# Gather products of the attention layer, run part by part over the groups of a half, with a wait per part

## The chip, the cores and the metric

One Trainium2 chip, one core. The metric is the device time of one execution in microseconds (us). TensorE (PE, with its weight loads as PEld), VectorE (DVE), ScalarE (ACT), GpSimd (POOL) and SyncE (SP) each run their own queue of instructions and wait for each other on semaphores.

## The reference, cut to what matters

The program is six layers on a residual of 2 x 512 rows of 256: feed-forward, attention, feed-forward, and then feed-forward, a state-space mixer, feed-forward. The change lies in the attention, whose keys and queries have one number per head and position. Each of the 128 heads uses only the 32 largest and the 32 smallest keys:

```python
k_idx = jnp.argsort(keys, axis=-1)
v_sorted = jnp.take_along_axis(v, k_idx[..., None], axis=2)
top_vals = v_sorted[:, :, -k:, :]
bot_vals = v_sorted[:, :, :k, :]
attn_top = jax.nn.softmax(q[..., None] * top_keys[:, :, None, :], axis=-1)
attn_bot = jax.nn.softmax(q[..., None] * bot_keys[:, :, None, :], axis=-1)
out = q_pos * out_top + (1.0 - q_pos) * out_bot
```

So the values of 2 x 32 chosen positions must be gathered for each head, in float32 accuracy.

## The kernel before, in words

Everything is written out by hand. One list of steps (`schedule()`) gives the order of the work, and each engine walks it and takes the steps that concern it. Semaphores say when an operand is ready; `begin` waits until a PSUM bank is free, `done` lets the last matmul of a tile raise the bank's semaphore.

The attention runs in four sets n = 0 to 3 (two batches of two half-sets of 64 heads, top and bottom side by side on the 128 partitions). For each set DVE finds the 32 keys and their positions, and splits a position into a low part b (32 values) and a high part a (16 values). The low part becomes one-hot rows, laid by ScalarE and four DMAs of SyncE into `OHB`, block-diagonal over four quadrants of 32 partitions (semaphore `onehot_in`).

The values of the set, transposed by DVE in blocks of 32 into `VB`, are split into three bf16 parts whose sum is the float32 number: ScalarE casts `VB` to part 0 (L1005, `vb_ready`), POOL subtracts it (L729), ScalarE casts the rest to part 1 (L1005, `vb_ready` again), POOL subtracts that into part 2 (L731, `v3_ready`). `vb_ready` thus stands at 2n + 1 and 2n + 2 when parts 0 and 1 of set n are there, and `v3_ready` at n + 1 when part 2 is.

The gather (`gather(n, i)`, matmuls at L1574) is done in two halves, i = 0 into bank 6 and i = 1 into bank 7. A half has 16 groups g. A group's stationary operand is 128x128 one-hots, its moving operand 32 columns of one part of V, and its result 32 columns of the bank, summed over the three parts: 48 matmuls per half, 384 in the kernel. Then DVE picks the right one of 16 columns by the high part (`pick_values`, L1271), once both halves are there, and builds the operand of the weighing.

Around the gathers PE runs the scores of four heads' rows (L1595, one matmul per quadrant), whose exponentials ScalarE takes (L933), the weighing (L1607), the transposes of the sums (L1617), the projections (L1516) and transposed queries (L1525). In the list, both halves of set 0 stand together, as do those of set 2; those of sets 1 and 3 have scores and weighing between them. ScalarE's cast of the next set's part 0 waits for the last matmul of the second half.

Of the kernel before, what the change touches and what calls it, by code (L numbers as in the profile page):

```python
# [349 lines left out]
def program(nc, x, cst, gu_idx, down_idx, lut, w_ug, w_dn, su_ug, su_dp, ws_ug, ws_dp,  # L350
# [7 lines left out]
    with ctx:  # L358
# [11 lines left out]
        def sem(name):  # L370
            return ctx.enter_context(nc.semaphore(name))
# [188 lines left out]
        vb_ready = sem("vb_ready")  # L560
        v_rest_ready = sem("v_rest_ready")
        v3_ready = sem("v3_ready")
# [925 lines left out]
        def _(pe):  # L1488
            def begin(*name):

                i, n = USES[name]
                if n > 1:
                    pe.wait_ge(bank_free[i], n - 1)
                return bank[i]

            def done(ins, *name):
                ins.then_inc(bank_full[USES[name][0]], 1)
# [65 lines left out]
            def gather(n, i):  # L1563

                if i == 0:
                    pe.wait_ge(onehot_in, 64 * (n + 1))
                    pe.wait_ge(v3_ready, n + 1)
                v3 = [v.rearrange("p (c a g) -> p c a g", c=2, a=16) for v in V3]
                ohb = OHB.rearrange("p (k j g) -> p g (k j)", g=G32, k=4)
                dst = begin("gat", n, i)  # L1570
                for g in range(16):
                    gg = 16 * i + g
                    for k in range(3):
                        ins = nc.tensor.matmul(dst[:, g * 32:(g + 1) * 32], ohb[:, gg],  # L1574
                                               v3[k][:, :, :, gg], start=(k == 0), stop=(k == 2))
                done(ins, "gat", n, i)

            def reorder(n):
# [76 lines left out]
            for kind, *at in SCHEDULE:  # L1655
                if kind == "front":
                    front(*at)
                elif kind == "foldug":

                    i = at[0]  # L1660
                    c, n = i // 4, i % 4
                    if i == 0:
                        pe.wait_ge(wug_in, 32)
                    dst = begin("foldug", i)
                    for k in range(KD):
                        ins = nc.tensor.matmul(dst[:, :], NHAD if (c and k) else HAD, WUGRAW[k][:, n * 512:(n + 1) * 512],  # L1666
                                               start=(k == 0), stop=(k == KD - 1))
                    done(ins, "foldug", i)
                elif kind == "folddn":

                    i = at[0]
                    if i == 0:
                        pe.wait_ge(wdn_in, 32)
                    dst = begin("folddn", i)
                    done(nc.tensor.matmul(dst[:, :], HAD, WDN[:, 2 * i:2 * i + 2, :].rearrange("p m n -> p (m n)"),
                                          start=True, stop=True), "folddn", i)
# [6 lines left out]
                elif kind == "qt":  # L1683
                    queries(*at)
                elif kind == "gather":
                    gather(*at)
                elif kind == "perm":
                    reorder(*at)
# [6 lines left out]
                elif kind == "oT":  # L1695
                    b = at[0]
                    pe.wait_ge(oh_ready, SETS * (b + 1))
                    for k in range(2):
                        dst = begin("oT", b, k)
                        for t in range(T):  # L1700
                            ins = nc.tensor.transpose(dst[:, t * P:(t + 1) * P], OH[:, t * D + k * P:t * D + (k + 1) * P], IDENT)
                        done(ins, "oT", b, k)
                elif kind == "conv":
                    b, c = at
                    dst = begin("conv", b, c)
                    for k in range(KD):
                        ins = nc.tensor.matmul(dst[:, :], WIN[:, k, DI + c * P:DI + (c + 1) * P], XT[b][:, k, :],  # L1707
                                               start=(k == 0), stop=(k == KD - 1))
                    done(ins, "conv", b, c)
                elif kind == "dt":  # L1710
# [4 lines left out]
                    dst = begin("dt", b)  # L1715
                    for t in range(T):
                        for k in range(KD):
                            ins = nc.tensor.matmul(dst[:, t * NH:(t + 1) * NH], XT[b][:, k, t * P:(t + 1) * P],
                                                   WIN[:, k, DI + CONVC:DI + CONVC + NH], start=(k == 0), stop=(k == KD - 1))
                    done(ins, "dt", b)  # L1720
                elif kind == "z":
                    b, t = at
                    dst = begin("z", b, t)
                    for k in range(KD):
                        ins = nc.tensor.matmul(dst[:, :], XT[b][:, k, t * P:(t + 1) * P], WIN[:, k, 0:DI],  # L1725
                                               start=(k == 0), stop=(k == KD - 1))
                    done(ins, "z", b, t)
                elif kind == "G":
                    b = at[0]
                    pe.wait_ge(xc_ready, CT * (b + 1))  # L1730
                    dst = begin("G", b)
                    for t in range(T):
                        ts = slice(t * P, (t + 1) * P)
                        ins = nc.tensor.matmul(dst[:, ts], XC[:, 4, ts], XC[:, 5, ts], start=True, stop=True)
                    done(ins, "G", b)
                    dst = begin("BT", b)
                    for t in range(T):
                        ts = slice(t * P, (t + 1) * P)
                        ins = nc.tensor.transpose(dst[:, ts], XC[:, 4, ts], IDENT)
                    done(ins, "BT", b)  # L1740
                elif kind == "xt":
                    b, t = at
                    dst = begin("xt", b, t)
                    for c in range(4):
                        ins = nc.tensor.transpose(dst[:, c * P:(c + 1) * P], XC[:, c, t * P:(t + 1) * P], IDENT)
                    done(ins, "xt", b, t)
                elif kind == "cum":

                    b, i = at
# [3 lines left out]
                    dst = begin("cum", b, i)  # L1753
                    for j in range(2 * i, min(2 * i + 2, NCUM)):
                        col = C_CUM + j * P
                        ins = nc.tensor.matmul(dst[:, (j - 2 * i) * T * NH:(j - 2 * i + 1) * T * NH], CST[:, col:col + P], DTA,
                                               start=True, stop=True)
                    done(ins, "cum", b, i)
                elif kind == "lev":
                    b, t, lv = at  # L1760
                    copied(pe, "G", b)
                    dst = begin("lev", b, t, lv)
                    if lv:
                        n = WLIST.index(("lev", b, t, lv))
                        pe.wait_ge(w_ready, n + 1)
                    done(nc.tensor.matmul(dst[:, :], GM4[:, t, lv, :], W[n % WBUFS] if lv else XDT[b][:, t, :],  # L1766
                                          start=(t == 0 and lv == LEVELS - 1), stop=True, skip_group_check=True), "lev", b, t, lv)
                elif kind == "off":

                    b, t = at  # L1770
                    dst = begin("off", b, t)
                    copied(pe, "st", b, t - 1)
                    done(nc.tensor.matmul(dst[:, :], XC[:, 5, t * P:(t + 1) * P], ST[b][(t - 1) % 2],
                                          start=True, stop=True, skip_group_check=True), "off", b, t)
                elif kind == "st":
                    b, t = at
                    n = WLIST.index(("st", b, t))
                    copied(pe, "BT", b)
                    dst = begin("st", b, t)
                    pe.wait_ge(w_ready, n + 1)  # L1780
                    done(nc.tensor.matmul(dst[:, :], BT[b][:, t * P:(t + 1) * P], W[n % WBUFS], start=True, stop=True), "st", b, t)
                elif kind == "yT":
                    b, t = at
                    wait_yg(pe, b, t)
                    dst = begin("yT", b, t)
                    for c in range(4):
                        ins = nc.tensor.transpose(dst[:, c * P:(c + 1) * P], XTOK[:, t, c * P:(c + 1) * P], IDENT)
# [60 lines left out]
```

## Time and profile before

| | us |
|---|---|
| median of 3 runs | 633.53 |
| lowest and highest | 630.69, 635.12 |
| profiled execution, its own time | 629.77 |
| its span, first to last instruction | 628.0 |
| PE busy | 560.2 |
| DVE busy | 392.1 |
| ACT busy | 211.6 |
| POOL busy | 188.0 |

All sums are made against the profiled execution, which lies 0.6% below the median. "Busy" of PE counts matmuls that overlap in the pipeline, so it is not a share of peak. A line such as L1574 is the line of the kernel as printed above. Where two stretches of the chain touch, nothing was waited for between them.

### The profile page before, as it was taken

How to read it: one execution, taken by the hardware profiler on the slowest of the kernel's cores; microseconds unless marked ns; L12 is line 12 of the kernel's file. 1: busy time of each engine (PE TensorE's matmuls, PEld its weight loads, DVE VectorE, ACT ScalarE, POOL GpSimd, SP SyncE). 2: the span in 40 equal slices, each digit the busy share in tenths (PEclk: the TensorE clock that was granted, in tenths of full speed). 3: DMA queues.
4: the chain of work that ended last, by engine and by line, in shares of the span. 5: the costliest groups of instructions: out<-in, count | busy, mean ns of one | idle time of the engine just before them, and what ended most of it. 6: DMA issues, size and time to landing. Idle time of an engine off the chain costs nothing.

```text
span 628.0 us, 7000 instructions
## 1 busy us (share of the span) xinstructions
PE 560.2 (89%) x2476; PEld 359.7 (57%) x2476; DVE 392.1 (62%) x715; ACT 211.6 (34%) x365; POOL 188.0 (30%) x177
## 2 busy tenths in 40 slices
PE   0789899969999988999999999978866997999997
PEld 0334347526574544867788866744323644578886
DVE  7978995897894483345561385365897667553220
ACT  0332120666556457212461255401224511221220
POOL 1100004033126223307532064437360754710000
PEclk9999999977885689999999999998998998999999
DMA  8600100000000000000200000000000000000000
GB/s 325 215 0 1 50 1 1 1 18 18 1 18 18 1 1 2 0 2 0 89 0 1 2 1 1 0 0 1 1 0 1 1 2 0 1 1 1 33 2 33
DMA packets 7106, 13.18 MB, mean 21 GB/s; under 512 B 2032, under 2 KB 5152, under 8 KB 6560
## 3 DMA queue, kind: packets, MB, share of 16 engines
q1 hardware_dynamic: 4480, 7.43, 3.6%
q10 hardware_dynamic: 2592, 5.30, 2.3%
q8 instruction: 20, 0.33, 0.2%
q14 instruction: 14, 0.11, 0.1%
HBM read 10.64 MB, written 1.05 MB: 19 GB/s over the span
## 4 chain that ended last, share of the span: by engine, by line
PE 71%; DVE 16%; ACT 6%; issue 4%; POOL 2%; DMA 0%; DVEq 0%; SPq 0%; POOLq 0%; ACTq 0%
PE bank L1560 21%; PE bank L1649 19%; PE bank L1766 5%; PE bank L1574 4%; PE bank L1595 4%; PE bank L1707 2%; DVE U L1116 2%; PE bank L1725 2%; PE bank L1607 2%; PE bank L1516 2%; DVE U L1123 2%; DVE U L1446 1%; PE bank L1505 1%; PE bank L1666 1%; DVE XH L1156 1%
## 5 line engine op out<-in xcount | busy, mean ns | idle before, releaser
L780 POOL TENSOR_TENSOR U<-HT,U 128x512 f32<-128x512 f32 x54 | 59.5, 1124 | 76.1 <-DVE HT L1466 34.0
L1766 PE MATMUL bank<-U 128*128 128x512 f32 x96 | 49.9, 626 | 14.1 <-DVE bank L1379 6.3
L1649 PE MATMUL bank<-WDN,HT 128*128 128x256 f32 x256 | 56.6, 379 | 0.0
L1560 PE MATMUL bank<-XTH,WUGH 128*128 128x512 f32 x128 | 55.5, 434 | 0.0
L1311 DVE SCALAR_TENSOR_TENSOR HT<-bank,WSUG,SG 128x512 f32<-128x512 f32 x32 | 23.9, 751 | 48.4 <-PE bank L1560 39.7
L1649 PEld LDWEIGHTS bank<-WDN,HT 128*128 128x128 f32 x256 | 48.5, 190 | 7.9 <-issue 1.4
L1379 DVE TENSOR_TENSOR bank<-bank,U 128x512 f32<-128x512 f32 x54 | 37.6, 698 | 24.4 <-PE bank L1766 20.8
L1560 PE MATMUL bank<-XTL,WUGH 128*128 128x512 f32 x128 | 50.4, 394 | 0.0
L1560 PE MATMUL bank<-XTH,WUGL 128*128 128x512 f32 x128 | 50.3, 393 | 0.0
L794 POOL TENSOR_TENSOR RSTD<-VEPS,NHALF 128x4 f32<-128x4 f32 x12 | 14.0, 1166 | 111.5 <-DVE VEPS L1145 111.5
L1560 PE MATMUL bank<-XT,WGHOST 128*128 128x512 f32 (+1 forms) x96 | 43.0, 596 | 4.7 <-DVE WGHOST L1128 2.1
L922 ACT ACTIVATE SG<-bank,WSUG 128x512 f32<-128x512 f32 x32 | 22.0, 686 | 71.2 <-PE bank L1560 66.8
L1649 PE MATMUL bank<-WGHOST,HT 128*128 128x256 f32 (+1 forms) x192 | 44.6, 386 | 1.1 <-DVE HT L1307 1.1
L1649 PEld LDWEIGHTS bank<-WGHOST,HT 128*128 128x128 f32 (+1 forms) x192 | 35.2, 189 | 10.7 <-issue 6.3
L1766 PEld LDWEIGHTS bank<-U 128*128 128x128 f32 x96 | 17.6, 197 | 38.3 <-issue 30.9
L1201 DVE SCALAR_TENSOR_TENSOR X<-bank,X 128x512 f32<-128x512 f32 x20 | 13.8, 690 | 40.6 <-PE bank L1649 40.5
L1595 PE MATMUL bank<-U 32*128 32x512 f32 x128 | 31.6, 862 | 4.3 <-ACT U L902 3.3
L1307 DVE TENSOR_TENSOR HT<-bank,SG 128x512 f32<-128x512 f32 (+1 forms) x24 | 16.4, 687 | 29.6 <-PE bank L1560 23.5
L1560 PEld LDWEIGHTS bank<-XT,WGHOST 128*128 128x128 f32 (+1 forms) x96 | 16.7, 179 | 31.1 <-issue 25.7
L918 ACT ACTIVATE SG<-bank 128x512 f32<-128x512 f32 (+1 forms) x24 | 14.3, 598 | 57.3 <-PE bank L1560 53.6
L1505 PE MATMUL bank<-CST,XH 128*128 128x128 f32 x96 | 14.2, 296 | 21.2 <-DVE XH L1156 21.2
L1574 PEld LDWEIGHTS bank<-U 128*128 128x128 bf16 x384 | 26.4, 159 | 6.5 <-issue 6.5
(210 smaller groups left out, 1106.8 us busy)
## 6 DMA issues: line engine op xcount, KB each, us to landing
U<-in_w_ug ACTq DMA_DIRECT2D x2, 1024.0 KB, 11.2
U<-in_w_in SPq DMA_DIRECT2D x1, 1344.0 KB, 5.6
U<-in_gu_idx SPq DMA_DIRECT2D x1, 1120.0 KB, 8.8
X<-in_x SPq DMA_DIRECT2D x2, 512.0 KB, 10.5
WDN<-in_w_dn ACTq DMA_DIRECT2D x2, 512.0 KB, 13.9
U<-HT SPq DMA_DIRECT2D x16, 64.0 KB, 2.0
CST<-in_cst ACTq DMA_DIRECT2D x1, 892.0 KB, 11.2
U<-in_down_idx SPq DMA_DIRECT2D x1, 640.0 KB, 19.5
```

The source lines that it names most:

```text
L780: nc.gpsimd.tensor_tensor(W[n % WBUFS].rearrange("p (h c) -> p h c", c=HP), xd, ft.unsqueeze(2).to_broadcast([P, NH, HP]), ALU.mult).then_ ...
L918: ins = nc.scalar.activation(SG[u % 2][0:rows, :], src[0:rows, :], ACT.Silu)
L922: ins = nc.scalar.activation(SG[u % 2][:, :], src[:, :], ACT.Silu, scale=WSUG16[:, M1 + m:M1 + m + 1])
L1307: ins = nc.vector.tensor_tensor(HT[b][0:rows, m, :], src[0:rows, :], SG[u % 2][0:rows, :], ALU.mult)
L1311: ins = nc.vector.scalar_tensor_tensor(HT[b][:, m, :], src[:, :], WSUG16[:, m:m + 1], SG[u % 2][:, :], ALU.mult, ALU.mult)
L1379: nc.vector.tensor_tensor(heads(src[:, :]), heads(src[:, :]), spread(FQ, lv - 1, t), ALU.mult).then_inc(freed, 1)
L1505: ins = nc.tensor.transpose(dst[:, t * P:(t + 1) * P], XH[:, t, k * P:(k + 1) * P], IDENT)
L1560: ins = nc.tensor.matmul(dst[0:rows, :], w, xt, start=(t == 0), stop=(t == len(terms) - 1))
L1574: ins = nc.tensor.matmul(dst[:, g * 32:(g + 1) * 32], ohb[:, gg], v3[k][:, :, :, gg], start=(k == 0), stop=(k == 2))
L1595: done(nc.tensor.matmul(dst[:, :], AW[n % 2][heads, i * P:(i + 1) * P], QS[b][s][heads, :], start=True, stop=True), "arg", n, i, quad)
L1649: ins = nc.tensor.matmul(dst[:, i * D:(i + 1) * D], lhs(2 * j + i), rhs, start=(m == 0 and i == 0), stop=(m == last and i == 1), skip_grou ...
L1766: done(nc.tensor.matmul(dst[:, :], GM4[:, t, lv, :], W[n % WBUFS] if lv else XDT[b][:, t, :], start=(t == 0 and lv == LEVELS - 1), stop=Tr ...
```

## The change

The loop over the three parts of V moves outside that over the 16 groups. In the first half of a set, a wait stands ahead of each part: for part 0 and part 1 on ScalarE's casts, for part 2 on POOL's subtraction. Before, one wait for part 2 stood ahead of everything. The start flag is set on the first matmul of the bank alone and the stop flag on the last one, where before each group of 32 columns had its own.

```diff
--- before.py
+++ after.py
@@ -1564,15 +1564,18 @@
 
                 if i == 0:
                     pe.wait_ge(onehot_in, 64 * (n + 1))
-                    pe.wait_ge(v3_ready, n + 1)
                 v3 = [v.rearrange("p (c a g) -> p c a g", c=2, a=16) for v in V3]
                 ohb = OHB.rearrange("p (k j g) -> p g (k j)", g=G32, k=4)
                 dst = begin("gat", n, i)
-                for g in range(16):
-                    gg = 16 * i + g
-                    for k in range(3):
-                        ins = nc.tensor.matmul(dst[:, g * 32:(g + 1) * 32], ohb[:, gg],
-                                               v3[k][:, :, :, gg], start=(k == 0), stop=(k == 2))
+                for k in range(3):
+                    if i == 0 and k < 2:
+                        pe.wait_ge(vb_ready, 2 * n + k + 1)
+                    elif i == 0:
+                        pe.wait_ge(v3_ready, n + 1)
+                    for g in range(16):
+                        gg = 16 * i + g
+                        ins = nc.tensor.matmul(dst[:, g * 32:(g + 1) * 32], ohb[:, gg], v3[k][:, :, :, gg],
+                                               start=(k == 0 and g == 0), stop=(k == 2 and g == 15), skip_group_check=True)
                 done(ins, "gat", n, i)
 
             def reorder(n):
```

The other engines' queues have the same instructions in the same order. On PE, where both halves of set 0 stand (bank 6 is the first half, bank 7 the second; lines of the changed kernel are three higher behind the change), the queue before reads:

```order
L1516 MATMUL bank2<-XT1,U 128x512 [waits bank_free2,bank_free5,bank_free4]
L1516 MATMUL bank2<-XT1,U 128x512
L1574 MATMUL bank6<-U 128x32 [waits bank_free6,v3_ready,onehot_in]
L1574 MATMUL bank6<-U 128x32 x47
L1574 MATMUL bank7<-U 128x32 [waits bank_free7]
L1574 MATMUL bank7<-U 128x32 x47
L1516 MATMUL bank3<-XT1,U 128x512 [waits bank_free3,bank_free5,bank_free4]
L1516 MATMUL bank3<-XT1,U 128x512
```

and of the changed kernel:

```order
L1516 MATMUL bank2<-XT1,U 128x512 [waits bank_free2,bank_free5,bank_free4]
L1516 MATMUL bank2<-XT1,U 128x512
L1577 MATMUL bank6<-U 128x32 [waits vb_ready,bank_free6,onehot_in]
L1577 MATMUL bank6<-U 128x32 x15
L1577 MATMUL bank6<-U 128x32 [waits vb_ready]
L1577 MATMUL bank6<-U 128x32 x15
L1577 MATMUL bank6<-U 128x32 [waits v3_ready]
L1577 MATMUL bank6<-U 128x32 x15
L1577 MATMUL bank7<-U 128x32 [waits bank_free7]
L1577 MATMUL bank7<-U 128x32 x47
L1516 MATMUL bank3<-XT1,U 128x512 [waits bank_free3,bank_free5,bank_free4]
L1516 MATMUL bank3<-XT1,U 128x512
```

The three passes of 16 matmuls of the first half are now apart, with a wait ahead of each; the second half has no new wait. In set 3, where scores (L1595) and weighing (L1607) of the set before stand ahead of the first half, PE's queue before is:

```order
L1607 MATMUL bank4<-HT1,U 32x512 [waits bank_free3,bank_free2,bank_free4,bank_free1,bank_free0]
L1607 MATMUL bank4<-HT1,U 32x512 x3
L1574 MATMUL bank6<-U 128x32 [waits bank_free6,v3_ready,onehot_in]
L1574 MATMUL bank6<-U 128x32 x47
L1595 MATMUL bank0<-U 128x512 [waits bank_free0,bank_free3,aw_ready]
L1595 MATMUL bank1<-U 128x512 [waits bank_free1]
```

and of the changed kernel (the same lines are L1598 and L1610 there):

```order
L1610 MATMUL bank4<-HT1,U 32x512 [waits bank_free3,bank_free2,bank_free4,bank_free1,bank_free0]
L1610 MATMUL bank4<-HT1,U 32x512 x3
L1577 MATMUL bank6<-U 128x32 [waits vb_ready,bank_free6,onehot_in]
L1577 MATMUL bank6<-U 128x32 x15
L1577 MATMUL bank6<-U 128x32 [waits vb_ready]
L1577 MATMUL bank6<-U 128x32 x15
L1577 MATMUL bank6<-U 128x32 [waits v3_ready]
L1577 MATMUL bank6<-U 128x32 x15
L1598 MATMUL bank0<-U 128x512 [waits bank_free0,bank_free3,aw_ready]
L1598 MATMUL bank1<-U 128x512 [waits bank_free1]
```

The place of the half between weighing and scores is the same; two waits have come into it.

## Rows read from the trace of the kernel before

**Rows 1.** The page, busy time (share of the span) and instructions of each engine.

```profile
PE 560.2 (89%) x2476; PEld 359.7 (57%) x2476; DVE 392.1 (62%) x715; ACT 211.6 (34%) x365; POOL 188.0 (30%) x177
```

**Rows 2.** The page, the chain that ended last, by engine and by line.

```profile
PE 71%; DVE 16%; ACT 6%; issue 4%; POOL 2%; DMA 0%; DVEq 0%; SPq 0%; POOLq 0%; ACTq 0%
PE bank L1560 21%; PE bank L1649 19%; PE bank L1766 5%; PE bank L1574 4%; PE bank L1595 4%; PE bank L1707 2%; DVE U L1116 2%; PE bank L1725 2%; PE bank L1607 2%; PE bank L1516 2%; DVE U L1123 2%; DVE U L1446 1%; PE bank L1505 1%; PE bank L1666 1%; DVE XH L1156 1%
```

**Rows 3.** Waits of PE, 130 to 215 us: total us, times, longest; first, last.

```profile
PE bank L1595 <- ACT U L902: 3.3, 2, 2.4
...
PE bank L1617 <- ACT U L1012: 0.6, 1, 0.6
```

**Rows 4.** Line L1574; durations in ns are minimum, median and maximum.

```profile
L1574 PEld LDWEIGHTS bank<-U x384: 135/156/187, 141.1 to 207.5; 128*128 128x128 bf16 x192
L1574 PE MATMUL bank<-U x384: 231/256/272, 142.0 to 207.6; 128*128 128x32 bf16 x192
...
  issue: 6.5, 7
```

**Rows 5.** The chain in order of time: start us, us, what; attention stage.

```profile
142.19 6.14 PE bank L1574 x96
...
156.93 1.78 PE bank L1525 x16
...
160.78 3.54 PE bank L1574 x48
...
165.39 1.00 PE bank L1607 x8
166.39 2.89 PE bank L1574 x48
...
181.37 6.92 PE bank L1574 x96
...
195.53 1.86 PE bank L1607 x8
197.40 3.55 PE bank L1574 x48
...
204.29 3.54 PE bank L1574 x48
```

**Rows 6.** Timeline of ACT and POOL (start us, us, what): V's parts, sets 0, 3.

```profile
136.77 2.13 POOL L731 TENSOR_TENSOR U<-HT,U 128x1024 bf16<-128x1024 f32 x1 [3.29 <-ACT U L1005]
...
188.39 1.06 ACT L1005 ACTIVATE U<-HT 128x1024 bf16<-128x1024 f32 x1 [6.28 <-PE bank L1574]
...
193.75 1.09 ACT L1005 ACTIVATE U<-HT 128x1024 bf16<-128x1024 f32 x1
...
194.92 2.13 POOL L731 TENSOR_TENSOR U<-HT,U 128x1024 bf16<-128x1024 f32 x1 [3.26 <-ACT U L1005]
```

**Rows 7.** SyncE's queue, the one-hot DMAs: set 3's issues; time to landing.

```profile
191.49 2.41 SPq L639 DMA_DIRECT2D U<-HT  x4
...
DMA to landing us min/median/max: 2.0/2.0/2.0
```

**Rows 8.** Three stretches of L1574: length, busy of PE and PEld, PEclk, DMA.

```profile
160.70:164.30 3.60, 3.59 (x48) 3.46 (x48) 1.00 0.00 0
166.30:169.20 2.90, 2.88 (x48) 2.84 (x48) 1.00 0.02 6
197.30:200.90 3.60, 3.57 (x48) 3.46 (x48) 0.50 0.00 0
```

**Rows 9.** Timeline, four consecutive narrow windows from 143.0 us, first matmul of each.

```profile
142.79 0.40 PE L1574 MATMUL bank<-U 128*128 128x32 bf16 x4
142.85 0.40 PE L1574 MATMUL bank<-U 128*128 128x32 bf16 x4
142.91 0.40 PE L1574 MATMUL bank<-U 128*128 128x32 bf16 x4
142.96 0.40 PE L1574 MATMUL bank<-U 128*128 128x32 bf16 x4
```

## The prediction, made before the changed kernel ran

> **What bounds the kernel now.** I read the page first. TensorE is busy in 560.2 of 628.0 us [rows 1], and the chain that ended last lies on PE for 71% of the span, with the gather products (L1574) at 4% [rows 2]. So the lines that change do lie on the path: whatever they gain or lose in pace is gained or lost by the kernel. What is not yet said is whether anything waits there. For that I read the waits of PE between 130 and 215 us, the attention stage. Four entries make 7.4 us, from 3.3 down to 0.6, every one ended by ScalarE, and none stands at L1574 [rows 3]. The line's own view agrees: its matmuls waited for nobody; only the weight loads show idle time, 6.5 us in 7 stretches, put down to "issue", while matmuls of the work ahead still ran [rows 4]. Last I followed the chain in time. There the reader is to see pieces that touch: the weighing at 165.39 takes 1.00 and ends at 166.39, where the 48 matmuls of one half start; the one at 195.53 takes 1.86, and the next half starts at 197.40 [rows 5]. PE came to every gather late, with its operands already there.
>
> How long they had been there: the third part of V is ready when POOL's subtraction (L731) ends, in the first of the four sets (set 0) at 136.77 + 2.13 = 138.90 and in the last (set 3) at 194.92 + 2.13 = 197.05 us [rows 6]. On the chain their gathers begin at 142.19 and 197.40 [rows 5]. The slack is 3.3 and 0.35 us; the two sets between have more than either. The one-hot DMAs land 2.0 us after their issue, and the last four of them are issued from 191.49 to 193.90, so they are in by some 195.9 [rows 7]. PE's own predecessor is what ends last, also where it is tightest.
>
> **The change part by part.** *The earlier start.* The wait for the third part moves behind the first 32 of 48 matmuls. In set 3, the tightest, the first part is ready at 189.45 (188.39 + 1.06) and the second at 194.84 (193.75 + 1.09) [rows 6], but PE is bound until 197.40 [rows 5]. Gain: 0. It buys cover only: 32 matmuls at 3.55/48 us are 2.37 us [rows 5], so POOL could now be 2.7 us later (0.35 + 2.37) before PE stops. Nobody is later or earlier for it either: the next set's cast on ACT and the picking on DVE wait for the last matmul of a half, which stays the 48th.
>
> *The pace of the matmuls.* The number stays: 384 matmuls and 384 weight loads of the same shapes. The gathers take 6.14 + 3.54 + 2.89 + 6.92 + 3.55 + 3.54 = 26.58 us of the chain, 69.2 ns each [rows 5]. Two paces occur in the old order: 2.89/48 = 60 ns in one half, 3.55/48 = 74 ns in most. The granted clock does not part them: 1.00 (2.4 GHz) both in the fast half at 166.3 and in the slow one at 160.7, and 0.50 (1.2 GHz) in the equally slow one at 197.3 [rows 8]. What would the new order change? Every matmul now has a new stationary operand and a new region of the bank, where before only one in three had. If either cost something, every third gap would stick out. In the fast stretch four matmuls in a row start at 142.79, 142.85, 142.91 and 142.96 [rows 9], 60, 60 and 50 ns apart at a resolution of 10: the three together 170 ns, and no gap among them can be above 70. So I take the pace as it is: 0. The bounds: all halves fast, 8 x 2.89 = 23.12, a gain of 3.5 us; all slow, 8 x 3.55 = 28.40, a loss of 1.8 us.
>
> *The waits.* Before, a set has the waits for V and for the one-hots at its first matmul; now two more stand behind the 16th and 32nd, eight in the kernel, all long fulfilled when PE comes there. The nearest row is the wait for the second bank in the middle of the two double stretches: 96 matmuls with it take 6.92 us, against 2 x 3.55 = 7.10 for two single halves [rows 5]. No price is visible, so 0. The upper end: if no weight load can run ahead of a wait, one load and one matmul stand one after the other, 156 + 256 ns in place of a pace of 72 [rows 4], 0.34 us each, eight times 2.7 us. Below nothing it cannot go.
>
> *The flags.* One start and one stop per bank in place of 16 of each are bits of instructions that run anyway: 0, with no end of its own.
>
> *What the next stage sees.* If PE moved by a us or two, the half-clock stretches could lie otherwise. One weighing takes 1.00 us at the full clock and 1.86 at the half one [rows 5], and the scores ahead of each have the same columns to stream; one such pair in or out of a slow stretch is, by twice 0.86, some 1.7 us either way. Taken: 0.
>
> Sum: 629.77 (span 628.0 and 1.8 around it) + 0 = 629.77. The profiled execution is 0.6% under the median of the three runs, 633.53, and their spread is 630.69 to 635.12. Without a change I forecast the median, **633.5 us**.
>
> **The rivals.**
> 1. *No change*, as above. Chance 0.78. Speaks for it: no wait at the line, touching pieces, level gaps.
> 2. *The pace improves.* Three accumulations in a row into one region could be what makes most halves run at 74 ns. Then all run at 60: 633.5 - 3.5 = 630.0 us. For it: the slow pace is not explained by the clock. Against it: the fast halves have the same three accumulations. Chance 0.08, and within 1%.
> 3. *The new waits cost, and the slow pace spreads.* 2.7 + 1.8 = 4.5 us: 638.0 us, still within 1%. Chance 0.08.
> 4. *Slower: repeated weights were cheap.* The place is the weight load ahead of each gather matmul. If the second and third load of the same one-hots are cheaper than the first, the old order paid for 128 and the new one pays for 384. The price by the nearest row, where every matmul has its own full load, though of f32: the transposed queries, 16 in 1.78 us, 111 ns each [rows 5]; it is an upper end. 384 x (111 - 69) = 16.1 us: 649.6 us. It decides from 6.3/384 = 16.4 ns on, that is above a mean pace of 85.6 ns. Against it: all 384 loads are in the trace, from 135 to 187 ns [rows 4], so none was left out, and the first of three shows no longer gap [rows 9]. Chance 0.03. The Trainium skill has the rule behind this rival ("TensorE: Matmul & The Clock Gate", Step-by-step: what each phase is for): weights typically stay in place over many matmuls, so that one load serves them all, and a loop that changes them each time gives that up. By that rule the sum would be the 649.6 us of this rival; the trace disagrees for this kernel, with as many loads as matmuls.
> 5. *Faster by over 1%.* It needs a wait that this trace lacks: were POOL's last part late in ordinary executions by more than here, the gain would be that lateness, at most 2.37 us per set. Four sets at the full 2.37 make 9.5 us, 624.0 us, but three of them have over 3 us of slack, and the fourth 0.35. Chance 0.03.
>
> That the change does not do what it says can be left out: the listing of PE's queue shows the passes and the waits between them.
>
> **How the numbers follow.** About 1% (6.3 us) is what a measurement of this kernel can tell from no change. Cases 1 to 3 lie within it with 0.94, less a little for what I don't see: same 0.91. Faster 0.04 (case 5 and some of what is unseen), slower 0.05 (case 4 and the same). The range reaches from case 2 less a little run-to-run spread, 629.5, to nearly case 3, 637.5; it leaves out the cases 4 and 5 and the far end of 3.
>
> **What would show it.** In the changed kernel's trace: no wait before the gather line and its first matmul still touching the end of the weighing ahead of it (right: the start was not bound); 384 loads and 384 matmuls, 24 to 28 us in the chain together (right: the pace); no gap above some 0.1 us after the 16th and 32nd matmul (right: the waits are free). Wrong would be a mean pace above 85 ns, a wait for POOL or ACT at the line, or one half after another at 60 ns, which would make case 2 true.

## The result: 0.46% faster, and the profile after

| | before | the change |
|---|---|---|
| median, executions | 633.16 us, 20 | 629.61 us, 20 |
| lowest and highest | 629.87, 635.12 | 627.86, 634.15 |
| ratio to before | | 0.9954, 95% interval 0.9937 to 0.9971 |
| profiled execution, its span | 629.77, 628.0 us | 629.00, 627.2 us |

The gain is 3.6 us. That is under the 1% set as the bound for "no change", and inside the forecast range, but the interval leaves no doubt that it is there; the forecast had put its centre at no gain at all, and the median lies 0.1 us above the lower end of the range. The two profiled executions differ by 0.8 us only, so the gain cannot be read from laying the two pages side by side. The page of the changed kernel, busy times and the chain by line, as in [rows 1] and [rows 2] of before:

```profile
PE 561.0 (89%) x2476; PEld 361.6 (58%) x2476; DVE 391.7 (62%) x715; ACT 211.1 (34%) x365; POOL 187.7 (30%) x177
...
PE bank L1560 24%; PE bank L1652 19%; PE bank L1769 5%; PE bank L1577 4%; PE bank L1598 3%; PE bank L1710 2%; PE bank L1728 2%; PE bank L1610 2%; PE bank L1516 2%; DVE U L1116 2%; DVE U L1446 1%; PE bank L1669 1%; PE bank L1505 1%; PE bank L1620 1%; DVE U L1347 1%
```

The gather line, now L1577, has the same counts and the same share of the chain. Its own view, which answers to [rows 4] (durations in ns; then what ended the idle time ahead of it, us and times):

```profile
L1577 PEld LDWEIGHTS bank<-U x384: 141/163/195, 141.5 to 208.4; 128*128 128x128 bf16 x192
L1577 PE MATMUL bank<-U x384: 234/256/272, 142.4 to 208.4; 128*128 128x32 bf16 x192
...
  issue: 5.5, 6
  DMA U<-HT: 0.8, 1
```

Still no matmul of the line waits. What differs shows in the chain (start us, us, what), to be held against [rows 5], together with the timeline of POOL (start us, us):

```profile
142.56 6.67 PE bank L1577 x96
...
161.69 3.44 PE bank L1577 x48
...
167.20 3.47 PE bank L1577 x48
...
184.39 6.78 PE bank L1577 x96
...
197.29 1.00 PE bank L1610 x8
198.29 3.50 PE bank L1577 x48
...
205.16 3.51 PE bank L1577 x48
```

```profile
197.63 2.20 POOL L731 TENSOR_TENSOR U<-HT,U 128x1024 bf16<-128x1024 f32 x1 [3.09 <-ACT U L1005]
```

In set 3 part 2 of V is ready at 199.83 us (197.63 + 2.20), but the gather has been running since 198.29. The old single wait would have held it for 1.5 us. In the profile of before there was nothing to hold: the gather started at 197.40, 0.35 us after part 2. The reason stands one row higher. The weighing ahead of set 3's gather took 1.86 us in that execution [rows 5] and takes 1.00 here, with the clock at its full level, and the scores ahead of it are shorter too: PE comes earlier, and part 2, which hangs on ScalarE and POOL, does not. Both count from the same event, the last matmul of set 2's gather, which ScalarE's cast of the next part 0 waits for. Part 2 comes 8.76 us behind it in the profile of before (188.29 to 197.05) and 8.66 us in that of the change (191.17 to 199.83); PE takes 9.11 us to the gather of set 3 in the one and 7.12 in the other.

### The profile page after: what moved, and what is told of

It is laid out like the page before. It is cut to its first block, busy times and chain, and to the rows that moved or that the text cites. A ratio compares the mean times of both kernels' runs of the same rounds, so it can differ in the third digit from the quotient of the medians.

```text
span 627.2 us, 7000 instructions
## 1 busy us (share of the span) xinstructions
PE 561.0 (89%) x2476; PEld 361.6 (58%) x2476; DVE 391.7 (62%) x715; ACT 211.1 (34%) x365; POOL 187.7 (30%) x177
## 4 chain that ended last, share of the span: by engine, by line
PE 74%; DVE 13%; ACT 6%; issue 3%; POOL 2%; DMA 0%; DVEq 0%; SPq 0%; POOLq 0%; ACTq 0%
PE bank L1560 24%; PE bank L1652 19%; PE bank L1769 5%; PE bank L1577 4%; PE bank L1598 3%; PE bank L1710 2%; PE bank L1728 2%; PE bank L1610 2%; PE bank L1516 2%; DVE U L1116 2%; DVE U L1446 1%; PE bank L1669 1%; PE bank L1505 1%; PE bank L1620 1%; DVE U L1347 1%
## 5 line engine op out<-in xcount | busy, mean ns | idle before, releaser
L1769 PE MATMUL bank<-U 128*128 128x512 f32 x96 | 51.5, 643 | 14.3 <-DVE bank L1379 6.2
L1560 PE MATMUL bank<-XT,WGHOST 128*128 128x512 f32 (+1 forms) x96 | 44.3, 615 | 3.9 <-DVE WGHOST L1128 2.1
L1598 PE MATMUL bank<-U 32*128 32x512 f32 x128 | 30.5, 815 | 4.4 <-ACT U L902 3.3
L1577 PEld LDWEIGHTS bank<-U 128*128 128x128 bf16 x384 | 27.2, 163 | 6.3 <-issue 5.5
```

Source lines behind the costliest of these rows:

```text
L1560: ins = nc.tensor.matmul(dst[0:rows, :], w, xt, start=(t == 0), stop=(t == len(terms) - 1))
L1598: done(nc.tensor.matmul(dst[:, :], AW[n % 2][heads, i * P:(i + 1) * P], QS[b][s][heads, :], start=True, stop=True), "arg", n, i, quad)
```

## Experiments

Every kernel was timed in five rounds (7 to 12 executions each) beside the kernel before. Its median in these three groups was 633.09, 633.01 and 632.90 us.

### The change again

No edit.

> The change once more, beside the kernel before on the same chip. If its gain of 0.46% is the kernel's and not the draw of executions, the ratio is again 0.994 to 0.997. If it was a draw of the half-clock stretches, the ratio is 1.000 within its interval, and executions of equal mean clock take equal time.

Measured: 628.85 us, ratio 0.9947 (0.9928 to 0.9965). The gain is the kernel's. The second half of the expectation was put as an alternative, and it can be looked at with the mean granted clock of each execution. Over 32 executions of before, time falls by 1.8 us per 0.01 of mean clock (a line fitted through them). The changed kernel's 27 executions lie 2.2 us below that line, and their mean clock is 0.946 against 0.941. So of a mean difference of 3.1 us, some 2.2 stand at equal mean clock and some 0.9 come with a higher one. This is a fit through scattered points, not a measurement of a cause.

### The order alone

The order and the flags are those of the change, the wait is the old one.

```diff
 if i == 0:
     pe.wait_ge(onehot_in, 64 * (n + 1))
+    pe.wait_ge(v3_ready, n + 1)
...
 for k in range(3):
-    if i == 0 and k < 2:
-        pe.wait_ge(vb_ready, 2 * n + k + 1)
-    elif i == 0:
-        pe.wait_ge(v3_ready, n + 1)
     for g in range(16):
```

> The new order and flags, but the old single wait for all three parts ahead of the half. Pace theory (matmuls that go on to another region and other weights run closer together): the whole gain stays, 629.5 us. Wait theory (the earlier start brings it): back to 633 us.

Measured: 632.54 us, ratio 0.9994 (0.9976 to 1.0012). The order of the matmuls brings nothing that shows within 0.2%; the pace theory falls. Its profile shows what the old wait does when PE comes early. The chain around set 3's gather:

```profile
196.59 1.00 PE bank L1607 x8
197.59 1.37 issue
198.96 3.53 PE bank L1574 x48
202.49 1.95 PE bank L1595 x8
204.44 1.76 PE bank L1607 x8
206.19 3.49 PE bank L1574 x48
```

```profile
196.73 2.13 POOL L731 TENSOR_TENSOR U<-HT,U 128x1024 bf16<-128x1024 f32 x1 [3.10 <-ACT U L1005]
```

The piece called "issue" is the stall: 1.37 us between the end of the weighing and the gather, which starts 0.10 us after part 2 (196.73 + 2.13 = 198.86). The chain does not name POOL here, since its inference found no releaser; the two rows together do.

### The flags alone

```diff
-ins = nc.tensor.matmul(dst[:, g * 32:(g + 1) * 32], ohb[:, gg],
-                       v3[k][:, :, :, gg], start=(k == 0), stop=(k == 2))
+ins = nc.tensor.matmul(dst[:, g * 32:(g + 1) * 32], ohb[:, gg], v3[k][:, :, :, gg],
+                       start=(k == 0 and g == 0), stop=(k == 2 and g == 15), skip_group_check=True)
```

> The old order and wait, but one start and one stop flag per bank in place of 16 each. Flag theory: 629.5 us. Pace and wait theory: 633 us.

Measured: 633.27 us, ratio 1.0008 (0.9988 to 1.0028). The flags cost nothing, and bring nothing.

### More waits in the old order

```diff
 for g in range(16):
     gg = 16 * i + g
+    if i == 0 and g in (5, 10):
+        pe.wait_ge(vb_ready, 2 * n + g // 5)
```

> The old order with the old wait ahead, and two more waits inside the first half of each set, long fulfilled (for the casts of parts 0 and 1), after 15 and 30 matmuls. Price of eight fulfilled waits: my forecast was 0, 633 us; at the upper bound of 0.34 us each 2.7 us more, 636 us. If added waits alone made the kernel faster (a shift of the instructions in their buffer), 629.5 us.

Measured: 632.67 us, ratio 0.9988 (0.9971 to 1.0005). Eight fulfilled waits have no price that shows: 2.7 us would have given 1.004, well outside. They bring nothing by themselves either.

### A wait per part in set 3 only

```diff
 if i == 0:
     pe.wait_ge(onehot_in, 64 * (n + 1))
+    if not (n == 3):
+        pe.wait_ge(v3_ready, n + 1)
...
-    if i == 0 and k < 2:
-        pe.wait_ge(vb_ready, 2 * n + k + 1)
-    elif i == 0:
-        pe.wait_ge(v3_ready, n + 1)
+    if i == 0 and (n == 3):
+        if k < 2:
+            pe.wait_ge(vb_ready, 2 * n + k + 1)
+        else:
+            pe.wait_ge(v3_ready, n + 1)
```

> New order; the wait per part in set 3 alone, sets 0 to 2 wait for all parts ahead of the half. Stall theory (the whole gain is the wait for part 2 in set 3, which in many executions ends after PE's own work): the whole gain, 629 to 630 us. If the waits of the other sets have a share, 630 to 633 us.

Measured: 628.66 us, ratio 0.9942 (0.9917 to 0.9967). The whole gain.

### A wait per part in sets 0 to 2 only

The same edit with the condition turned round (n < 3).

> The counterpart: a wait per part in sets 0 to 2, and one wait for all parts in set 3. Stall theory: no gain, 633 us, and where the weighing ahead of set 3 runs at the full clock, the trace shows PE idle by 1.2 to 1.4 us ahead of that gather. Theory that any placement of more waits helps: 629.5 us.

Measured: 632.16 us, ratio 0.9999 (0.9981 to 1.0018). None of it. The expected idle time was not in this profile, whose weighing ended late, at 199.45, after part 2 at 199.10; it is one of the executions in which nothing is seen.

### The old order, with the gather of set 3 later

```diff
-(1, 3): [("gather", 3, 0)],
-(2, 0): [("gather", 3, 1), ("values", 3), ("perm", 3)],
+(2, 0): [("gather", 3, 0), ("gather", 3, 1), ("values", 3), ("perm", 3)],
```

> The kernel before with the first half of set 3's gather moved behind the next scores and weighing, next to the second half (DVE picks after both anyway). Nothing else changed, so part 2 is long ready there. Stall theory: the stall goes without any new order or wait, 629.5 to 630.5 us. If the order of the passes were what counts: 633 us.

Measured: 630.94 us, ratio 0.9968 (0.9947 to 0.9990). With neither new order nor new waits, taking the gather out of part 2's way brings 2.1 us of the 3.6, or 0.32 of the 0.46%. That is 0.4 us short of the expected range, and the interval reaches from a fifth of the gain to all of it.

### The old order, part 2 of set 3 late

```diff
 else:
+    if n == 3:
+        link(nc.gpsimd.tensor_tensor(V3[2], VB, V3[1], ALU.subtract))
     nc.gpsimd.tensor_tensor(V3[2], VB, V3[1], ALU.subtract).then_inc(v3_ready, 1)
```

> The kernel before with POOL's subtraction of part 2 done twice in set 3, so part 2 comes 2.2 us later. Stall theory: the stall of 1.3 us grows to 3.5 us, and 0 where there was none grows to 1.8 us: 2 us and more slower than before, 635 to 636 us. If the wait never decides (my prediction had 0.35 us of slack): 1.8 us slower at most. If it is no limit at all: 633 us.

Measured: 634.94 us, ratio 1.0036 (1.0015 to 1.0056), 1.9 us slower for 2.2 us of lateness. The time does not part the two readings, as a wait with 0.35 us of slack would have given up to 1.8 us too. The trace does. The chain has the stall where it should be, and 2.4 us longer than in the order alone:

```profile
197.58 1.00 PE bank L1609 x8
198.57 3.77 issue
202.34 3.58 PE bank L1576 x48
```

### The new order, part 2 of set 3 late

The same edit of POOL on the changed kernel.

> The changed kernel with POOL's subtraction of part 2 done twice in set 3 (2.2 us later), the partner of the same edit on the kernel before. Stall theory: the first two passes (2.3 us) cover it; where PE comes early a stall of about 1.4 us stands between the second and the third pass. 630 to 631.5 us, about 4 us below the partner's 634.9.

Measured: 632.96 us, ratio 0.9992 (0.9971 to 1.0013). The mechanism is as expected, the size only in part. The timeline of PE shows two passes, 32 matmuls, that run while part 2 is missing, and a stall of 1.42 us ahead of the third:

```profile
198.60 2.45 PE L1579 MATMUL bank<-U 128*128 128x32 bf16 x32
202.47 1.31 PE L1579 MATMUL bank<-U 128*128 128x32 bf16 x16 [1.42 <-POOL U L733]
```

But by the medians the kernel is 3.4 us slower than the change, not 1 to 2, and 2.0 us below its partner in the old order instead of 4. By the ratios, each against the kernel before beside it, it is 2.4 us (0.9992 against 0.9954) and 2.8 us (1.0036), each give or take 2. So a stall of 1.42 us in this place seems to cost more than its length, but the intervals do not settle it.

### The new order, with the gather of set 3 later

The edit of the schedule on the changed kernel.

> The changed kernel with the first half of set 3's gather moved next to the second, as in the run on the kernel before (630.9). Stall theory: with no stall left in either, both orders give the same time, 630 to 631.5 us, and the later place costs the changed kernel 1 to 2 us.

Measured: 630.97 us, ratio 0.9978 (0.9958 to 0.9999), against 630.94 with the old order. Once the gather stands where part 2 is ready, both orders give the same time; nothing of the change is left once there is no stall to avoid. By the medians the later place is worse by 1.4 us than the changed kernel, as expected, though the intervals of the two ratios touch. It also explains why the same move in the old order fell short of the whole gain.

### The new order, ScalarE's cast of part 1 earlier

```diff
-("cast", 3, 0), ("lay", 3), ("values", 2)],
-(1, 2): [("cast", 3, 1), ("combine", 0)],
+("cast", 3, 0), ("lay", 3), ("cast", 3, 1), ("values", 2)],
+(1, 2): [("combine", 0)],
```

> The changed kernel with ScalarE's cast of part 1 of set 3 ahead of the four exponentials that it stood behind. Part 2 is ready some 2 us earlier, but the exponentials start some 1.5 us later and the weighing waits for them. If what is left of the stall still cost time, faster than 629; by my reading nothing is left and it is the same or up to 1.5 us slower, 629 to 631 us.

Measured: 634.52 us, ratio 1.0028 (1.0009 to 1.0047): 4.9 us slower than the change, where at most 1.5 was expected. ScalarE now waits for POOL with four exponentials behind it, and PE's scores wait for those. The waits of PE from 185 us on, the one that is new:

```profile
PE bank L1598 <- ACT HT L933: 1.6, 1, 1.6
```

So 1.6 us of idle PE stand beside 4.9 us in the result. The rest is not the idle time itself: the granted clock from 195 to 232 us is 0.64 here, the lowest of all profiles, against 0.82 in that of the change.

### The late part 2 of the old order, with PE kept busy

On top of the old order with part 2 late:

```diff
 if i == 0 and n == 3:
+    pe.wait_ge(vb_ready, 2 * n + 1)
+    for g in list(range(16)) + list(range(8)):
+        nc.tensor.matmul(dst[:, g * 32:(g + 1) * 32], ohb[:, g], v3[0][:, :, :, g], start=True, stop=True)
     pe.wait_ge(v3_ready, n + 1)
```

> The kernel before with part 2 of set 3 done twice, and PE kept busy in the stall by 24 matmuls more (1.7 us, part 0 alone, overwritten afterwards). If the idle time of PE costs only itself: 634.9 us as without them, and the same mean clock, 0.938. If it also costs clock in what follows: 1 us or more faster, 633 to 634 us, mean clock 0.942 and above.

Measured: 636.51 us, ratio 1.0060 (1.0037 to 1.0084); mean clock 0.936 against 0.938 without the filling. The expected gain of 1 us failed: neither clock nor time came back. In the timeline of PE the filling lies wholly inside the stall:

```profile
198.59 1.88 PE L1577 MATMUL bank<-U 128*128 128x32 bf16 x24
202.03 1.20 PE L1582 MATMUL bank<-U 128*128 128x32 bf16 x14 [1.55 <-POOL U L733]
```

But 1.55 us of idle time are left behind it, as much as the whole stall of the old order (1.2 to 1.4 us), so the run does not show what happens when PE has no idle time there; it does not clear the idle time as a cause. The 1.6 us more in the median are not in this place of the profile: its span is 1.8 us longer than that of the run without the filling (635.1 against 633.3), and 1.4 of them lie far behind, in the mixer (see the size, below). In executions whose weighing ends late the filling would lie on the path, which I did not see in a trace.

## Why the prediction was right, and which step failed

**The number was lucky.** The forecast was no change, 633.5 us, and the median moved to 629.61, clear of noise. It stayed inside the range by 0.1 us, and the lower end of the range came from case 2, the faster pace, which did not happen. The change again (628.85) and the waits in set 3 alone (628.66) lie below the range. Right were that the change is worth under 1%, and that order, flags and fulfilled waits are worth nothing.

**The wait in set 3 (the step that failed).** The step is *the earlier start*, put down as "Gain: 0". I read a slack of 0.35 us and took it as a property of the kernel. It was one of that execution. Where the profiles have PE and part 2 in set 3 (end of the weighing; end of POOL's L731; idle time of PE; all in us):

| profile | weighing ends | part 2 ready | idle |
|---|---|---|---|
| before | 197.40 | 197.05 | 0 |
| order alone | 197.59 | 198.86 | 1.37 |
| flags alone | 200.76 | 200.41 | 0 |
| more waits | 200.48 | 201.59 | 1.21 |
| waits in sets 0 to 2 | 199.45 | 199.10 | 0 |
| part 2 late, old order | 198.57 | 202.24 | 3.77 |
| the change | 198.29 | 199.83 | 0 |
| the change again | 198.52 | 200.06 | 0 |
| waits in set 3 | 197.83 | 199.36 | 0 |

These profiles show two patterns. In one the weighing runs at the half clock, 1.86 us, and ends 0.35 us after part 2; in the other it runs at the full clock, 1.00 us, and PE is there 1.1 to 1.5 us ahead of part 2 (in the old order with part 2 late, ahead of where it would be without the 2.2 us). The weighing alone turns the sign, but its 0.86 us make only 0.5 us of stall. The rest is in the scores ahead of it, here in the profiles of before and of the order alone:

```profile
192.11 3.42 PE L1595 MATMUL bank<-U 32*128 32x512 f32 x8
194.08 2.52 PE L1595 MATMUL bank<-U 32*128 32x512 f32 x8
```

Together they are 0.90 + 0.86 = 1.76 us, which turns 0.35 us of slack into a stall of 1.4 us, close to the 1.37 measured. The numbers for this were in my prediction: a slack of 0.35 us, and some 1.7 us for a pair of scores and weighing in or out of a slow stretch. I used the 1.7 for "what the next stage sees" and not for the slack, whose sign it turns. The mean granted clock of the order alone lay between 0.929 and 0.961 in its 12 executions. The Trainium skill says of the clock ("TensorE: Matmul & The Clock Gate", What's actually happening) that its monitor runs free of the kernel's start, so the same work meets it in another phase each time. The spread of those 12 executions agrees, though it does not show the reason.

**Rival 5** had the mechanism, POOL's last part late in ordinary executions. I gave it 0.03, as a way to a gain of over 1%, and left out what it would give in one set only, which is what happened: set 3 alone carries the gain (0.9942 with its waits, 0.9999 without, and the intervals are apart). That this wait is the cause is shown. How many executions of the kernel before stall there is not: of the five profiles with the old wait in its old place and part 2 on time, two do.

**The cover** was sized right: two passes are 2.45 us in the trace of the late part 2, forecast 2.37. What the changed kernel has left of it is 0.8 us (198.29 + 2.33 against 199.83).

**The size.** A stall of 1.2 to 1.4 us, in some of the executions, does not make 3.6 us. Part of the rest shows right behind it. From the end of the weighing to the start of set 3's second half the order alone takes 197.59 to 206.19, 8.60 us; the change again takes 5.55:

```profile
197.53 1.00 PE bank L1610 x8
198.52 3.49 PE bank L1577 x48
202.01 1.07 PE bank L1598 x8
203.08 1.00 PE bank L1610 x8
204.07 3.50 PE bank L1577 x48
```

Of these 3.05 us, 1.37 are the stall, and 1.64 are scores and weighing at the half clock (1.95 + 1.76 against 1.07 + 1.00). It is not so in every execution: in the first profile of the change the same piece takes 6.87 us (198.29 to 205.16), and in that of before, without a stall, 6.89 (197.40 to 204.29 [rows 5]). The granted clock from 195 to 232 us (length, busy of PE, PEld, DVE, ACT and POOL, then PEclk, DMA) in the profiles of before, of the flags alone and of more waits:

```profile
195.00:232.00 37.00, 34.91 (x228) 19.11 (x226) 18.85 (x34) 18.13 (x37) 14.67 (x12) 0.70 0.00 1
```

```profile
195.00:232.00 37.00, 35.23 (x228) 18.24 (x225) 19.76 (x37) 20.92 (x43) 14.90 (x13) 0.68 0.03 8
```

```profile
195.00:232.00 37.00, 33.99 (x229) 17.52 (x228) 19.94 (x37) 20.99 (x42) 16.07 (x13) 0.72 0.03 8
```

and of the change, the change again and the waits in set 3:

```profile
195.00:232.00 37.00, 34.98 (x242) 19.50 (x241) 21.38 (x40) 20.62 (x42) 14.70 (x12) 0.82 0.03 8
```

```profile
195.00:232.00 37.00, 33.65 (x238) 19.12 (x242) 21.23 (x41) 20.97 (x42) 14.81 (x12) 0.86 0.03 8
```

```profile
195.00:232.00 37.00, 33.58 (x241) 18.73 (x239) 21.29 (x38) 20.28 (x41) 14.85 (x12) 0.86 0.03 8
```

The other two with the old wait have 0.81 (order alone) and 0.80 (waits in sets 0 to 2). So the three without the wait have a better clock there than the five with it, by 0.01 to 0.18. That the stall is the reason is not shown. Among the five, the two that stalled have 0.81 and 0.72, and the three that did not have 0.70, 0.68 and 0.80. The old order with the gather of set 3 later has no stall and 0.75, the new order with it later 0.81, and the new order with part 2 late, which does stall, 0.77.

Time also differs far behind the attention, in work that no edit touches. In the state-space mixer, the 96 matmuls of L1766 stand in the profiles of before, of the order alone, of the change and of the change again as (durations in ns, then first and last start):

```profile
L1766 PE MATMUL bank<-U x96: 591/592/1190, 407.8 to 554.5; 128*128 128x512 f32 x96
L1766 PE MATMUL bank<-U x96: 591/592/1191, 408.0 to 557.3; 128*128 128x512 f32 x96
L1769 PE MATMUL bank<-U x96: 591/592/1192, 407.0 to 553.7; 128*128 128x512 f32 x96
L1769 PE MATMUL bank<-U x96: 591/592/1192, 407.4 to 553.6; 128*128 128x512 f32 x96
```

From first to last start that is 146.7, 149.3, 146.7 and 146.2 us. Of the 3.5 us by which the spans of the order alone and the change differ (630.7 and 627.2), some 1.0 stands ahead of this line and some 2.6 within it. The flags alone and more waits take 149.4 and 149.3 us here too, at a granted clock from 408 to 566 us of 0.94 like the order alone; before, the change and the change again have 0.95 to 0.96. The waits in sets 0 to 2 take 146.8, the waits in set 3 146.2, the late part 2 of the old order 146.7 without the filling and 148.1 with it. So the profiles put the size down to three things: the stall, half-clock stretches in the attention, and a mixer that is up to 3.2 us longer in some executions. Whether removing the stall makes the last two rarer, or they fell so in these profiles, stays open.

**The pace** of the matmuls: forecast 26.58 us for all gathers, measured 6.67 + 3.44 + 3.47 + 6.78 + 3.50 + 3.51 = 27.37. The prediction read the fast pace in one half of before. It was in two: the 6.14 us for 96 matmuls in set 0 [rows 5] are too short for two slow halves of some 3.5. It did not come back in the profile of the change, but it is not a matter of the order, since the order alone has it in set 0 as well:

```profile
142.35 6.08 PE bank L1574 x96
142.20:144.70 2.50, 2.50 (x46) 2.50 (x45) 2.47 (x3) 2.22 (x4) 0.00 (x0) 0.50 0.00 0
```

The second line is the window in which the fast half ran, at a granted clock of 0.50, so the clock does not part the paces in this direction either. The order alone is worth nothing (0.9994). Rival 2 would have given 630.0 us, close to what was measured, and is still wrong: a time that fits is no proof.

**The waits** cost nothing (0.9988 with eight added), as forecast, so rival 3 is out. **Rival 4**, dearer loads of changing weights, is out as well: the order alone would have been at 649.6 us by it. Its premise, that repeated weights were cheap, had nothing to stand on here: there are 384 loads for 384 matmuls in both orders.

**The telltales** I named were true of the changed kernel: no wait at the line, the gather touching the weighing, 384 loads. They were true in the profile of before too, which is why they could not tell.

## What to carry to other kernels

A slack between an engine and an operand read from one profile holds only for the clock of that execution. Where the work ahead of the wait is PE's and the operand comes from other engines, work out both arrivals: take from PE's side what its last pieces take at the full clock, and see whether the sign of the slack turns. Splitting a sum so that the part which is ready first is used first cost nothing that shows on PE's side here, and was worth something only where that sign turns; one such place of four carried all of the gain. A gain of this size has to be taken from many executions, as single profiles differ by as much.

## What the runs showed of the hardware

- A short stall of PE in the attention stage can stand beside a loss of more than its length, but there is no fixed factor. With 1.6 us of idle time ahead of the scores the kernel was 4.9 us slower. With 1.42 us in the new order with part 2 late it was 3.4 us slower by the medians and 2.4 by the ratios, give or take 2. In the old order 2.2 us more of lateness cost 1.9 us. Where the profiles show the rest, it stands in half-clock stretches; what brings them is not shown.
- The same 96 f32 matmuls of the mixer, in instructions that no edit touched, took 146.2 to 149.4 us from first to last start, depending on the execution.
- Pairs of a 128x128 bf16 weight load and a matmul of 32 columns ran at two paces: 60 ns or less in a few halves, and 70 to 75 ns in most [rows 5, 8]. Each occurs at either clock level and in either order. What sets the slower pace is not known.
- Semaphore waits that are already fulfilled cost nothing measurable between matmuls (0.9988 with eight more), nor do start and stop flags (1.0008 with one of each per bank in place of 16).
